# Moving the second half of a layer normalization behind the leaf number of tree 3

## The diff under test

In VectorE's `trees`, the call of `norm_rest` goes from p = 3, where it stood behind the low part of tree 2 and ahead of the second decision of tree 3, to p = 4, behind the leaf copy of tree 3 and ahead of its low part.

```diff
@@ -1266,6 +1266,8 @@
                         decide(g, p)
                     if p - 1 in LEAVES:
                         index(g, p - 1)
+                    if p == 4 and following:
+                        norm_rest(g + 1, 1 - par)
                     if first(g):
                         last_tail(p)
                     if 2 <= p <= PAR:
@@ -1274,8 +1276,6 @@
                         low_x3(g + 1, 1 - par)
                     if p == 1 and following:
                         norm_stats(g + 1, half + par, 1 - par)
-                    if p == 3 and following:
-                        norm_rest(g + 1, 1 - par)
                     if p - 4 in LEAVES:
                         leaf_add(g, par, p - 4)
                     if p - 3 in LEAVES:
```

## The program it belongs to

```python
h = weight[x] + (lora_A[x] @ lora_B) * SCALING           # embedding
h = h + attention(layernorm(h))                          # 16 heads, relative keys and values, causal
y = layernorm(h)
logits = y @ W_in.T + b_in                               # 8 trees of 255 nodes, depth 7
decisions = logits > 0                                   # path from root to leaf of each tree
out = (silu(logits) * on_path).reshape(B, WIDTH) @ W_out.T
h = h + out
```

## The kernel as it stood

| | us |
|---|---|
| median of 3 timed runs | 1063.37 |
| lowest and highest | 1057.42, 1063.87 |
| the profiled execution | 1061.69 |
| its span, first to last instruction | 1059.9 |
| TensorE matmul busy (share of the span) | 960.7 (91%) |
| VectorE busy | 748.6 (71%) |
| ScalarE busy | 664.2 (63%) |
| GpSimd busy | 275.7 (26%) |

### Profiler output for the unedited kernel

How to read it: one execution, slowest core, us unless ns; L and a number is a source line. 1 busy time by engine, 2 the same in 40 slices (tenths; PEclk the granted TensorE clock), 3 DMA queues, 4 the chain that set the end, 5 groups by cost and what they waited for, 6 DMA issues and landing times.

```text
span 1059.9 us, 28497 instructions
## 1 busy us (share of the span) xinstructions
PE 960.7 (91%) x11008; PEld 841.3 (79%) x11008; DVE 748.6 (71%) x1516; ACT 664.2 (63%) x1768; POOL 275.7 (26%) x304
## 2 busy tenths in 40 slices
PE   3998989899898998989999989887989999999998
PEld 2776778799787897978988878875868888788787
DVE  3797866576565775656766648567959879879877
ACT  2465777667576676676776765585645755755744
POOL 4333000011121121212121221215333623623624
PEclk9998979899999999999999989989999999999999
DMA  5588692543752655436526426425344624524524
GB/s 184 160 237 250 194 263 57 99 89 96 162 100 57 146 100 131 91 83 148 101 82 164 78 72 156 142 63 129 110 122 137 174 79 145 167 79 146 145 81 136
DMA packets 104929, 136.62 MB, mean 129 GB/s; under 512 B 10584, under 2 KB 88816, under 8 KB 104688
## 3 DMA queue, kind: packets, MB, share of 16 engines
q0 software_dynamic: 19712, 63.21, 25.1%
q1 hardware_dynamic: 85104, 71.84, 24.5%
HBM read 97.18 MB, written 37.75 MB: 127 GB/s over the span
## 4 chain that ended last, share of the span: by engine, by line
PE 63%; DVE 13%; ACT 9%; issue 7%; DMA 4%; POOL 2%; SPq 0%; DVEq 0%; POOLq 0%; ACTq 0%
PE ps L1620 10%; PE ps L1471 9%; PE ps L1412 8%; PE ps L1599 7%; PE ps L1392 7%; PE ps L1434 6%; PE ps L1451 4%; ACT probs L820 3%; PE ps L1424 3%; PE ps L1507 3%; DVE stats L214 2%; DMA qk_d<-parts 1%; POOL leaf_rows L674 1%; DVE m_lo L1199 1%; PE ps L1608 1%
## 5 line engine op out<-in xcount | busy, mean ns | idle before, releaser
L820 ACT ACTIVATE probs<-ps,neg_max 128x128 f32<-128x128 f32 (+1 forms) x512 | 235.8, 535 | 36.7 <-DVE neg_max L1073 35.4
L1073 DVE TENSOR_REDUCE neg_max<-ps 128x2 f32<-128x512 f32 (+1 forms) x192 | 133.0, 693 | 118.8 <-PE ps L1424 117.8
L674 POOL DMA_INDIRECT leaf_rows<-leaf,leaf_at x128 | 131.1, 1024 | 165.6 <-DVE leaf_at L1213 130.0
L923 ACT ACTIVATE acts<-ps,small 128x512 f32<-128x512 f32 x96 | 65.4, 681 | 113.7 <-PE ps L1608 74.6
L1392 PE MATMUL ps<-q_stack,r_stack 97*128 97x64 bf16 x1536 | 117.5, 234 | 19.1 <-ACT att_b L832 9.1
L820 ACT ACTIVATION_READ_ACCUMULATOR probs<-ps,neg_max 128x1 f32 x512 | 129.9, 263 | 0.0
L1434 PE MATMUL ps<-ident,probs 128*128 128x128 f32 x768 | 121.7, 283 | 1.8 <-ACT probs L820 1.8
L1392 PEld LDWEIGHTS ps<-q_stack,r_stack 97*128 97x128 bf16 x1536 | 98.9, 112 | 27.3 <-ACT att_b L832 17.3
L1620 PE MATMUL ps<-wo_hi,m_hi 128*128 128x256 f32 x384 | 113.2, 295 | 1.8 <-DVE m_lo L1199 1.4
L1620 PE MATMUL ps<-wo_lo,m_hi 128*128 128x256 f32 x384 | 109.6, 285 | 0.0
L1620 PE MATMUL ps<-wo_hi,m_lo 128*128 128x256 f32 x384 | 109.3, 285 | 0.0
(11 more groups left out here) (134 smaller groups left out, 2102.6 us busy)
## 6 DMA issues: line engine op xcount, KB each, us to landing
qk_d<-parts SPq DMA_DIRECT2D x32, 384.0 KB, 3.6
q_stack<-qk_d SPq DMA_DIRECT2D x48, 256.0 KB, 5.9
k_stack<-qk_d SPq DMA_DIRECT2D x192, 64.0 KB, 2.8
k_stack<-qk_d SPq DMA_DIRECT2D x48, 128.0 KB, 5.0
h_d<-h_new SPq DMA_DIRECT2D x8, 512.0 KB, 2.9
v_d<-v_out SPq DMA_DIRECT2D x8, 512.0 KB, 4.7
v_in<-v_d SPq DMA_DIRECT2D x8, 512.0 KB, 5.3
y_d<-y1s POOLq DMA_DIRECT2D x32, 128.0 KB, 4.1
```

The lines of the kernel that those rows point to most:

```text
L674: pool.indirect_dma_start(leaf_rows[r][:, i, :], None, leaf, off).then_inc(leaf_loaded[r], 16)
L820: ins = nc.scalar.activation(pr[:, cols], sc[:, cols], ACT.Exp, bias=neg_max[:, x:x + 1], accum_out=sums[par][:, x // XB, x % XB:x % XB + 1])
L1073: nc.vector.tensor_reduce(neg_max[:, s * XP[par]:(s + 1) * XP[par]], ps[:, 2 + s % 2, :].rearrange("p (x s) -> p x s", x=XP[par]), AX.X, A ...
```

## A guess before measuring

TensorE was taken as the bound, with 63% of the chain of waits. Gains of 4.3 us in six steady groups and 1.2 in group 0 sum to 5.5; from 1062.5 that gives 1057.0 us, range 1052.0 to 1064.0.

## Measured

Faster: a run takes 0.58% less time than it did.

The changed kernel's median is 1058.78 us (1051.0 to 1063.9, 20 runs), against 1063.58 for the kernel before beside it (1057.42 to 1070.78, 20 runs). The ratio is 0.9942, 95% interval 0.9921 to 0.9963: about 6.2 us less, within 1%. So the change is clear of noise, though it is smaller than 1%. The forecast was 1057.0, within 1%.

The account below looks back on a forecast made before the run.

Parts of the forecast that it names:

- What leaves the old place: Ahead of tree 3's second decision: the 1.15 us chain leaves, and TensorE's 1.09 us stall there goes altogether.
- Points 1 to 3, the new place: At tree 4: 0.44 us of the normalization falls into idle time, 0.71 does not; a new 0.37 us TensorE stall appears.
- point 1: VectorE, group 2: tree 4's first decision at 831.00, the normalization 0.83 later at 831.83, handing over 1.15 later at 832.98.
- Point 4, ScalarE: ScalarE's normalized rows wait for the moved chain, end near 835.2, leaving 0.6 us of cover before tree 4's activation.
- Point 5, the rest of the group: After tree 4: VectorE stays about 0.45 us early, TensorE 0.72; some products may wait a few tenths; loads follow their semaphores.
- The sum: Six steady groups gain 0.72 us each, 4.3 together; with group 0's 1.2 that makes 5.5 us.
- Group 0: Ahead of tree 3's leaf number: TensorE's 4.21 us idle becomes 3.0, a gain of 1.2, with nothing coming back.
- None comes back: Rival, chance 0.12: tree 3's stall goes and no stall appears at tree 4; 7.7 us gained, 1054.8.
- The clock: Rival, chance 0.06: group 0's granted clock does not fall behind the shorter idle; 1.7 us more, 7.2 in all, 1055.3.
- All given back: Rival, chance 0.20: steady groups lose at tree 4 all they gained; only group 0's 1.2 us stays, 1061.3.
- Slower by gathers that hold up the chain: Rival, chance 0.04: GpSimd's gathers lengthen the moved chain by 1.90 us; 5.9 us slower, 1068.4.

Follow-up runs that it names:

- second experiment: Changed kernel with the normalization's second half moved behind the low part of tree 3, ahead of tree 1's products; 1061.12 us, one execution, period 40.12.
- third experiment: Changed kernel with the normalization's second half behind tree 4's leaf copy and ScalarE's normalized rows one tree later; median 1055.12 us, ratio 0.9926 to the kernel before.
- the twelfth: Changed kernel with the Newton step of the tree stage's normalizations done twice, ten chained operations instead of six; 1067.20 us, one execution, period 40.24.
- the eleventh: Changed kernel with only the load of h moved to wait for the third leaf addition; median 1058.08 us, ratio 0.9947 to the kernel before.
- the first: Changed kernel with the normalization's second half moved ahead of tree 4's first decision; median 1061.42 us, ratio 0.9984 to the kernel before.
- fourth: Kernel before, chain in its old place, without the Newton step in the tree stage's normalizations (two operations of six left); 1068.62 us, one execution, period 40.50.
- eighth experiment: Order of the third experiment, with the load of h waiting for the second leaf addition; median 1065.33 us, ratio 0.9995 to the kernel before.
- seventh experiment: The change in group 0 only, groups 1 to 6 keeping the normalization in its old place; 1066.06 us, one execution, period 40.13.
- the ninth: Order of the first experiment, with the load of h waiting for the third leaf addition; median 1055.80 us, ratio 0.9919 to the kernel before.
- the fifth: Order of the first experiment, with the load of h waiting for the second leaf addition; median 1055.22 us, ratio 0.9895 to the kernel before.
- the tenth: Order of the third experiment, with the load of h waiting for the third leaf addition; median 1060.39 us, ratio 0.9966 to the kernel before.

## Afterwards

### Why the prediction was right, by its steps

- **What leaves the old place.** Confirmed: the loss at tree 3, 1.09 in group 2 and 1.03 to 1.10 over the groups, is nil in all six. Second and third experiment leave the place free in other ways, with the same result.
- **Points 1 to 3, the new place.** The normalization followed the leaf copy without a gap, ended after 1.15, and the low part followed at once. The new loss was put at 0.37 and measured 0.20 to 0.35. In group 2 the 0.10 of difference is in point 1: the normalization was put 0.83 behind the start of tree 4's first decision, as in group 7, and came 0.73 behind it (826.38 to 827.11). By the second experiment VectorE idles 0.45 at this place, and a chain behind the low part hides nothing; by the twelfth a longer chain adds its length to the loss. That is the mechanism as it was argued: what is gained is the idle time in which the chain lies.
- **Point 4, ScalarE.** About 0.9 of idle time and 0.6 of cover were forecast; 0.83 and 0.61 are there.
- **Point 5, the rest of the group.** "Some products may wait a few tenths" is right (0.25 to 0.9, at no cost by the eleventh), and so is the microsecond of slack, by the first. But the sentence that SyncE's loads follow their semaphores passed over the step with the least margin. The load of h is released by VectorE's first addition, which the change brings forward with everything else; it stayed 0.65 behind the last gather of tree 3 (0.76 before). Orders that put it half a microsecond ahead of a gather lose 1.0 to 1.3 us a group, by the first, fourth and eighth experiment against the same orders with the load elsewhere. The forecast did not fail on it, but it had no row that excluded it.
- **The sum.** 0.72 a group was forecast and 0.71 measured; that they agree to 0.01 is in part luck, since the loss that left was 1.06 on average and not 1.09, and the one that came 0.30 and not 0.37. **Group 0** gave 1.8 instead of 1.2. The chain's part came nearly as forecast, 1.3. The term took GpSimd's addition as fixed, which is 0.3 of the rest; for the other 0.2 no row is shown, and both lie within what executions differ by. With the 1.0 of group 1 the tree stage gained 6.4 in the profile against 5.5; the timed medians differ by 4.8, and the ratio says 6.2.
- **The rivals.** None comes back (1054.8): fell, 0.27 comes back at tree 4. The clock: 0.65 against 0.64 behind an idle time 1.6 shorter, so it gave nothing in this profile. But VectorE's order does not settle it: in the eleventh experiment, with the same order in group 0, it was 1.00 behind that idle time (738.41 to 743.11), and it fell in group 1 instead. All given back (1061.3): fell; it is the case of the second experiment. Slower by gathers that hold up the chain (1068.4): fell, the chain takes 1.15 in both places in group 2. The Trainium skill (SBUF — State Buffer, Who interferes with whom) was weighed for that; group 0 bears it out again for GpSimd's additions (2.96 instead of 0.41 in the seventh experiment). For gathers the prediction stretched it: the same section infers that issuing a DMA from GpSimd does not collide with a VectorE `tensor_tensor`, and the 1.15 agrees with that.

The best orders tried are the third and the ninth: periods 39.09 and 39.25 against 39.44 of after, so 2.1 and 1.1 us for six groups. Their ratios to the kernel before, 0.9926 and 0.9919, are better than the 0.9942 of after, but the intervals overlap, as does that of the fifth (0.9895, 4 runs, period 39.36), and the tenth, the third with a later load, has 0.9966 at a period of 39.11. That they beat after is shown in the steady groups, not in the time of the whole kernel. What decides whether the clock falls in groups 0 and 1 stays open.

### What to carry to other kernels

A chain that no engine awaits soon belongs in idle time of its own engine: find the operation that waits anyway, put the chain right ahead of it, and charge what is left over to the next result that the bounding engine needs. A group without the moved work, like the last one here, gives the slot times for that sum. Then list what the engine releases elsewhere when it gets earlier, the DMAs above all, and how far each stands from a transfer that someone waits for.

### What the runs showed of the hardware

A load of 512 KB that SyncE issued close to an indirect gather made that gather's rows late. With the load half a microsecond ahead the rows were used 5.7 to 7.1 us behind the gather's issue (first and fourth experiment, groups 2 to 5), with the load 0.65 behind 5.5 to 6.2 (after, groups 1 to 5), with the load 1.55 ahead 3.8 to 4.6 (fifth, tree 4), and with no load near they were there after 4.0 (ninth, and group 6 of the first). In the last case no product waited; the landings of tree 3's last gathers took 3.9 to 4.0 there.

A VectorE operation with two SBUF inputs that met GpSimd's addition in group 0 ended soon after it, however long that took. A low part ended 0.56 behind the end of the addition in before and in after (736.31 less 735.75; 733.91 less 733.35) and in eight of the experiments, with durations from 1.21 to 3.33; a splitting of output weights ended 0.3 behind it in the second, seventh and ninth, one of input weights 0.56 in the fourth. It had not always begun second: in those three and in the third and fourth experiment the trace has VectorE's operation begin 0.32 to 0.65 ahead of the addition.

Beside GpSimd's gathers five of the six moved operations, among them the four with two SBUF inputs, took 0.16 to 0.17 each in after, groups 1 to 6. The `tensor_scalar` at line 234, with a single input, took 0.17 to 0.31 there, 0.17 in before and 0.30 to 0.40 in the second experiment. In after this is the difference between the longest and the shortest chain; no experiment isolates its cause.

The granted clock behind nearly the same wait was 1.00 in some executions and lower in others: 1.00 in 5 of 14 behind tree 1's leaf number of group 1, and 0.50, 0.64 to 0.65 or 1.00 behind tree 3's of group 0.
